# Four normalised row blocks made by ScalarE with scale and bias per token, the instruction orders found anew, no constant products

### Which function is being tuned?

```python
def _layernorm(x, axis=-1, eps=1e-05):
    m = jnp.mean(x, axis=axis, keepdims=True)
    v = jnp.var(x, axis=axis, keepdims=True)
    return (x - m) / jnp.sqrt(v + eps)
...
x = x + _layernorm(_L0_attn_ref(_layernorm(x), ...))   # stage 0: softmax attention, 16 heads of 64
x = x + _layernorm(_L0_ffn_ref(_layernorm(x), ...))    # stage 1: shared + 8 routed experts, top 2
x = x + _layernorm(_L1_attn_ref(_layernorm(x), ...))   # stage 2: gated linear attention, 16 heads of 8
x = x + _layernorm(_L1_ffn_ref(_layernorm(x), ...))    # stage 3: shared + 16 routed experts, top 2
```

```python
    Q, K, V = ((x @ W.T).reshape(B, L, H, d) for W in (Wq, Wk, Wv))
    KV = jnp.einsum('blhd,blhe->blhde', K, V)
    g = jax.nn.sigmoid(x.reshape(B, L, H, d) @ gw.T)
    log_c = jnp.clip(jnp.cumsum(jnp.log(g), axis=1), -30.0, 30.0)
    Gc = (jnp.exp(log_c) + 1e-06)[..., None]
    R = jax.nn.silu(K @ sw.T)[..., None]
    S = jnp.cumsum(KV * R / Gc, axis=1) * Gc
    out = jnp.einsum('blhd,blhde->blhe', Q, S).reshape(B, L, D) @ Wo.T
```

### What was edited?

For stages 2 and 3 and both sequences, `make_y` moves from VectorE to ScalarE. VectorE computes `y_shift = -mean * rstd` for both tiles in one small instruction (`make_y_shift`), and ScalarE then computes `x * rstd + y_shift` tile by tile, where VectorE computed `(x - mean) * rstd`. Stages 0 and 1 keep the form of before. `transpose_y` waits for another semaphore in those four cases, and `take_shift`, which writes `x` again, waits until ScalarE has read it. The calls of `keep` are gone. All lists of calls, the table of banks and the choice of engine for the kinds of work in `BY` are others than before, in all stages: the diff has some 400 changed lines of them, shown here only around the linear attention. Three of the placements by name: `make_y(3, 1)` stands in ScalarE's list among the `silus` and `b_copy` calls of the second experts, the table load for `exp` there now stands ahead of `yT_hi(3, 1)`, and the `take_shift` of one sequence moved from the end into the second experts.

```diff
+Y_BY_ACT = {(2, 0), (2, 1), (3, 0), (3, 1)}
+Y_PLACE = {k: sum((j in Y_BY_ACT) == (k in Y_BY_ACT) for j in list(Y_NO)[:i]) for i, k in enumerate(Y_NO)}
...
+        y_shift = sb("y_shift", [P, STREAMS, TT])
...
+        y_shift_ready, y_by_act = sem("y_shift_ready"), sem("y_by_act")
...
-            def keep(i):
-                pe.wait_ge(const_rest_loaded, 16)
-                b = take("keep", i, until=[])
-                pe.matmul(b[:, 0:P], c("ones"), c("tri"), start=True, stop=True)
...
                 for t in range(TT):
-                    pe.wait_ge(y_ready, TT * k + t + 1)
+                    pe.wait_ge(y_by_act if (stage, n) in Y_BY_ACT else y_ready, TT * Y_PLACE[stage, n] + t + 1)
                     ins = pe.transpose(tile(b, t), y[:, n, t, :], ident)
...
             transpose_back(2, 1)
-            keep(19)
-            keep(15)
-            lin_queries_across(0)
             lin_cross(0)
-            keep(14)
             lin_state(0, 0, 0)
-            keep(17)
             lin_state(0, 0, 1)
             lin_state(0, 1, 0)
+            lin_state(0, 1, 1)
             transpose_y(2, 1)
-            lin_state(0, 1, 1)
...
+            def make_y(stage, n):
+                act.wait_ge(y_shift_ready, Y_PLACE[stage, n] + 1)
+                for t in range(TT):
+                    act.activation(y[:, n, t, :], x[:, n, t, :], ACT.Identity, scale=rstd["y"][:, n, t:t + 1],
+                                   bias=y_shift[:, n, t:t + 1]).then_inc(y_by_act, 1)
...
             lin_qT_copy(0)
+            make_y(2, 1)
             yT_hi(2, 1)
...
             lin_qT_copy(1)
+            make_y(3, 0)
             lin_oT_copy(1)
             yT_copy(1, 0)
             yT_hi(3, 0)
             route_exp(0)
             silus(18)
             b_copy(18)
+            b_copy(19)
             silus(19)
-            b_copy(19)
             silus(20)
+            make_y(3, 1)
             b_copy(20)
             yT_copy(1, 1)
-            yT_hi(3, 1)
             exp_table()
             route_exp(1)
+            yT_hi(3, 1)
...
+            def make_y_shift(stage, n):
+                dve.wait_ge(rstd_ready, STAT_NO[stage, n, "y"] + 1)
+                dve.scalar_tensor_tensor(out=y_shift[:, n, :], in0=mean_var["y"][:, n, :, 0], scalar=-1.0, in1=rstd["y"][:, n, :],
+                                         op0=ALU.mult, op1=ALU.mult).then_inc(y_shift_ready, 1)
...
             def take_shift(n):
                 own.after("shift", 3, n)
+                if (3, n) in Y_BY_ACT:
+                    dve.wait_ge(y_by_act, TT * Y_PLACE[3, n] + TT)
```

More of the change, by code:

```diff
@@ L136 @@
[L136 to L147, removed]
@@ new lines @@
+BY = {("piece", 0): "dve", ("piece", 2): "dve", ("piece", 3): "dve", ("piece", 4): "dve", ("piece", 7): "dve",
+      ("piece", 13): "dve", ("piece", 19): "dve", ("piece", 22): "dve", ("piece", 24): "dve", ("h_hi", 3): "dve",
+      ("h_hi", 9): "dve", ("h_hi", 10): "dve", ("h_hi", 14): "dve", ("h_hi", 16): "dve", ("h_hi", 17): "dve",
+      ("h_hi", 18): "dve", ("h_lo", 0): "dve", ("h_lo", 3): "dve", ("h_lo", 4): "dve", ("h_lo", 5): "dve",
+      ("h_lo", 7): "dve", ("h_lo", 13): "dve", ("h_lo", 16): "dve", ("h_lo", 17): "dve", ("h_lo", 19): "dve",
+      ("h_lo", 21): "dve", ("h_lo", 25): "dve", ("fold", 1): "dve", ("fold", 3): "dve", ("outer", 0): "dve",
+      ("outer", 2): "dve", ("probs", 10): "dve", ("probs", 13): "dve", ("probs", 29): "dve", ("chunk", 0): "dve",
+      ("chunk", 3): "dve", ("chunk", 6): "dve", ("t", 1): "dve", ("t", 6): "dve", ("t", 11): "dve", ("t", 14): "dve",
+      ("t", 18): "dve", ("t", 20): "dve", ("t", 24): "dve", ("t", 29): "dve", ("t", 31): "dve", ("v", 0): "dve",
+      ("v", 2): "dve", ("v", 5): "dve", ("v", 6): "dve", ("w_hi", 1): "dve", ("w_hi", 4): "dve", ("w_hi", 5): "dve",
+      ("w_hi", 8): "dve", ("w_lo", 0): "dve", ("w_lo", 1): "dve", ("w_lo", 2): "dve", ("w_lo", 3): "dve",
+      ("w_lo", 4): "dve", ("w_lo", 6): "dve", ("w_lo", 8): "dve"}
@@ L821, in _ @@
             transpose_probs(23)
+            project_out(8)
+            project_qk(15)
+            transpose_probs(24)
             transpose_y(1, 0)
-            project_qk(15)
-            project_out(8)
-            transpose_probs(24)
-            project_out(9)
-            route(0, 0)
             mix(10)
             mix(11)
+            route(0, 0)
+            transpose_probs(25)
             scores(15)
-            transpose_probs(25)
+            project_out(9)
             transpose_probs(26)
+            project_out(10)
@@ L849, in _ @@
+            transpose_probs(28)
+            up_b(2)
+            gates_across(0, 0)
+            up_a(3)
+            transpose_probs(29)
+            transpose_probs(30)
+            project_out(12)
+            transpose_probs(31)
+            gate_map(1)
             up_b(3)
-            gate_map(1)
-            transpose_probs(30)
+            project_out(13)
+            mix(14)
             up_a(4)
-            transpose_probs(31)
+            mix(15)
+            up_b(4)
+            project_out(14)
@@ L869, in _ @@
             up_b(6)
-            gate_map(5)
+            up_a(7)
             down(1)
-            up_a(7)
+            fold_gate()
+            down(2)
             up_a(8)
-            down(2)
+            up_b(7)
+            down(3)
             gate_map(6)
-            down(3)
+            transpose_y(1, 1)
+            up_b(8)
             down(4)
-            up_b(7)
-            transpose_y(1, 1)
+            route(0, 1)
+            gate_map(7)
+            up_a(9)
             down(5)
-            gate_map(7)
@@ L898, in _ @@
             up_a(13)
+            transpose_back(2, 0)
+            gate_map(11)
+            gate_map(12)
             up_b(12)
             up_b(13)
+            down(9)
+            gate_map(13)
+            up_a(14)
             up_b(14)
-            gate_map(11)
+            gate_map(14)
             up_b(15)
-            up_a(14)
-            gate_map(12)
-            gate_map(13)
             up_a(15)
-            down(9)
+            up_a(16)
+            down(10)
             up_b(16)
-            gate_map(14)
@@ L911, in _ @@
-            up_a(16)
+            down(11)
             gate_map(15)
-            down(10)
+            gate_map(16)
+            down(12)
+            transpose_y(2, 0)
             up_a(17)
-            transpose_y(2, 0)
-            down(11)
-            gate_map(16)
             up_b(17)
@@ L1166, in _ @@
             w_hi(2)
+            w_hi(3)
             exps(0)
@@ L1169, in _ @@
             qk_hi(1)
-            v_copy(0, 0)
             qk_hi(2)
+            w_hi(7)
             exps(1)
             qk_hi(3)
+            v_copy(0, 1)
+            exps(2)
             t_copy(0)
-            exps(2)
+            qk_hi(4)
             exps(3)
@@ L1178, in _ @@
             exps(5)
-            qk_hi(4)
             exps(6)
+            o_hi(0)
+            t_copy(2)
+            t_copy(3)
             qk_hi(5)
             exps(7)
-            t_copy(3)
             qk_hi(6)
-            o_hi(0)
+            o_hi(1)
+            w_hi(9)
             t_copy(4)
@@ L1188, in _ @@
             exps(8)
-            o_hi(1)
             exps(9)
-            t_copy(6)
+            exps(10)
+            exps(11)
+            v_copy(0, 3)
             t_copy(7)
-            exps(10)
+            exps(12)
+            t_copy(8)
             yT_hi(0, 1)
-            exps(11)
-            exps(12)
             o_hi(2)
+            o_hi(3)
+            t_copy(9)
             split_chunk(1)
-            o_hi(3)
             qk_hi(7)
-            t_copy(8)
+            qk_hi(8)
+            split_chunk(2)
+            t_copy(10)
             exps(13)
-            qk_hi(8)
-            t_copy(10)
             o_hi(4)
+            v_copy(1, 0)
+            qk_hi(9)
             exps(14)
-            w_hi(9)
-            qk_hi(9)
-            t_copy(11)
-            t_copy(13)
             exps(15)
@@ L1214, in _ @@
             exps(17)
+            t_copy(12)
+            t_copy(13)
             exps(18)
-            t_copy(14)
+            t_copy(15)
             qk_hi(10)
+            o_hi(6)
+            qk_hi(11)
+            t_copy(16)
+            exps(19)
             split_chunk(4)
-            o_hi(6)
-            exps(19)
             o_hi(7)
-            qk_hi(11)
+            exps(20)
+            exps(21)
             qk_hi(12)
-            exps(20)
+            make_outT(1, 0)
             t_copy(17)
-            t_copy(18)
-            make_outT(1, 0)
-            exps(21)
             exps(22)
+            v_copy(1, 3)
             t_copy(19)
+            split_chunk(5)
             exps(23)
@@ L1233, in _ @@
             exps(24)
-            t_copy(20)
             qk_hi(13)
             qk_hi(14)
+            t_copy(21)
             o_hi(9)
             exps(25)
-            t_copy(21)
             t_copy(22)
             exps(26)
+            exps(27)
```

(260 more changed lines are left out.)

435 lines of the change are left out of this document (189 added, 246 removed), and 47 rows, old and new, of the table HOMES.

### Where does the old version spend its time?

How to read it: one execution, slowest core, us unless ns; L and a number is a source line. 1 busy time by engine, 2 the same in 40 slices (tenths; PEclk the granted TensorE clock), 3 DMA queues, 4 the chain that set the end, 5 groups by cost and what they waited for, 6 DMA issues and landing times.

```text
span 179.4 us, 4074 instructions; the slowest of 8 cores (178.6 to 179.4 us)
## 1 busy us (share of the span) xinstructions
PE 166.2 (93%) x1306; PEld 141.8 (79%) x1306; DVE 157.6 (88%) x492; ACT 118.0 (66%) x314; POOL 103.3 (58%) x137
## 2 busy tenths in 40 slices
PE   7789999999999999998999999999799898899980
PEld 6558868787798787797899999999557377889970
DVE  1389999989999999889669898999999969789995
ACT  2248999879958999993643464586123029999830
POOL 1227978987799756973436404760740724754761
PEclk9999999999999999999999999999999999999998
DMA  4896403034343001200000000000000000000002
GB/s 98 163 337 234 136 4 132 7 130 126 120 152 103 34 0 25 112 0 0 4 0 0 5 0 0 2 4 0 0 0 4 2 0 0 4 0 0 2 5 59
DMA packets 4165, 8.98 MB, mean 50 GB/s; under 512 B 432, under 2 KB 2096, under 8 KB 4144
## 3 DMA queue, kind: packets, MB, share of 16 engines
q1 hardware_dynamic: 3568, 8.45, 15.4%
q10 hardware_dynamic: 576, 0.26, 0.5%
HBM read 8.45 MB, written 0.26 MB: 49 GB/s over the span
## 4 chain that ended last, share of the span: by engine, by line
PE 70%; DVE 11%; ACT 5%; DMA 4%; issue 4%; POOL 2%; SPq 0%; POOLq 0%; DVEq 0%
PE bank L178 19%; PE bank L173 11%; PE bank L574 9%; PE bank L561 8%; PE bank L543 7%; PE bank L661 5%; DMA raw<-in_w_qkv 4%; PE bank L669 3%; PE bank L717 2%; ACT b_part L1091 1%; DVE stats L1556 1%; ACT L1081 1%; ACT silu L1081 1%; DVE kv L1929 1%; PE bank L647 1%
## 5 line engine op out<-in xcount | busy, mean ns | idle before, releaser
L1405 POOL TENSOR_SCALAR probs<-probs,inv_sum 128x256 f32<-128x256 f32 x60 | 31.2, 537 | 9.0 <-DVE inv_sum L1677 9.0
L173 PE MATMUL bank<-yT_hi,up_hi 128*128 128x256 f32 x108 | 31.6, 293 | 0.9 <-DVE h L1853 0.7
L1043 ACT ACTIVATE probs<-bank,neg_max 128x256 f32<-128x256 f32 x64 | 30.1, 487 | 3.2 <-DVE neg_max L1672 2.9
L178 PE MATMUL bank<-yT_lo,up_hi 128*128 128x256 f32 x108 | 30.2, 280 | 0.6 <-DVE yT_lo L1586 0.6
L178 PE MATMUL bank<-yT_hi,up_lo 128*128 128x256 f32 x108 | 30.1, 279 | 0.0
L1424 POOL TENSOR_TENSOR hw_lo<-h,hw_hi 128x512 fp32r<-128x512 f32 (+1 forms) x16 | 18.1, 1144 | 10.8 <-ACT hw_hi L1156 7.0
L173 PEld LDWEIGHTS bank<-yT_hi,up_hi 128*128 128x128 f32 x108 | 20.3, 188 | 2.2 <-DVE h L1853 0.9
L1672 DVE TENSOR_REDUCE neg_max<-bank 128x2 f32<-128x512 f32 x32 | 21.4, 676 | 0.0
L178 PEld LDWEIGHTS bank<-yT_lo,up_hi 128*128 128x128 f32 x108 | 20.3, 188 | 0.8 <-DVE yT_lo L1586 0.8
L178 PEld LDWEIGHTS bank<-yT_hi,up_lo 128*128 128x128 f32 x108 | 20.3, 188 | 0.0
L1379 POOL TENSOR_TENSOR rstd_branch<-var_eps,const 128x2 f32<-128x2 f32 x8 | 6.2, 776 | 22.7 <-DVE var_eps L1565 22.7
(11 more groups left out here) (218 smaller groups left out, 501.8 us busy)
## 6 DMA issues: line engine op xcount, KB each, us to landing
raw<-in_w SPq DMA_DIRECT2D x9, 576.0 KB, 4.0
raw<-in_w_qkv SPq DMA_DIRECT2D x4, 256.0 KB, 8.2
raw<-in_w_out SPq DMA_DIRECT2D x1, 512.0 KB, 8.5
small<-in_small SPq DMA_DIRECT2D x1, 431.0 KB, 8.6
raw<-in_w_qkv SPq DMA_DIRECT2D x2, 192.0 KB, 8.0
const<-in_const SPq DMA_DIRECT2D x1, 269.0 KB, 8.6
x<-in_x SPq DMA_DIRECT2D x2, 128.0 KB, 5.6
out<-x SPq DMA_DIRECT2D x2, 64.0 KB, 1.6
```

The lines of the kernel that those rows point to most:

```text
L173: pe.matmul(out, wh, xh, start=start, stop=False)
L178: ins = pe.matmul(out, lhs, rhs, start=False, stop=(stop and i == 1))
L1043: ins = act.activation(probs[:, u % 4, q * N:(q + 1) * N], at("score", u)[:, q * N:(q + 1) * N], ACT.Exp, bias=neg_max[:, u % 4, q:q + 1], ...
L1405: ins = pool.tensor_scalar(v, v, inv_sum[:, u % 4, q:q + 1], 1.0, ALU.mult, ALU.mult)
```

### What were the times without the change?

| | |
|---|---|
| time, median of 3 runs | 181.59 us (181.51 to 182.04) |
| the profiled execution's own time | 181.2 us |
| its span on the slowest core, and on all cores | 179.4 us, 178.6 to 179.4 us |
| mean granted TensorE clock of the cores | 0.991 to 0.999 |
| TensorE busy | 166.2 us (93%) |
| VectorE busy | 157.6 us (88%) |
| ScalarE busy | 118.0 us (66%) |
| GpSimd busy | 103.3 us (58%) |

### What was expected?

The prediction took VectorE to set the pace around the linear attention. Its terms, 0.86 - 0.2 - 0.3 + 0.2, gave about 0.6 us gained, with new orders 1 us either way: 181.0 us, range 179.2 to 182.8.

### Faster or slower?

The edit cost 2.2% of the run time.

The changed kernel takes 185.45 us (median of 4, 185.23 to 186.43) against 181.60 us (181.51 to 182.04): slower by 2.2%, ratio 1.0216 with a 95% interval of 1.0199 to 1.0233. All cores end later, and not alike.

What follows compares the result with a forecast made beforehand.

Steps and rivals of the forecast that it cites:

- the moved rows: Four row normalisations of stages 2 and 3 moved to ScalarE: 0.86 us freed, less 0.2 and 0.3 us.
- the new orders: Changed call orders in the other stages: unknown sign, sized at 1 us either way.
- strongest way to a slower end: Linear attention without constant products: TensorE idles longer, clock drops to 1.2 GHz for a few us, 183.0 us; slower 0.27.
- TensorE time that could be given back: Twelve constant records, some 0.11 to 0.2 us each, mostly in waiting time: removal gains 0.2 us.
- ScalarE's pass: Row normalisation on ScalarE: two tiles take about what VectorE's did, 0.28 us a tile, overlapping.
- the hand-over: Rows to transpose: about 0.2 us later each; half shows where other VectorE work fills the time, minus 0.2 us.
- VectorE's freed time: Linear attention, VectorE's bound: 0.43 us freed by each of two make_y calls, 0.86 us together.
- the first row block: make_y(2, 0) in the first experts, where TensorE is busy throughout: frees nothing that ends last.
- the sum: Whole kernel: 0.86 - 0.2 - 0.3 + 0.2, about 0.6 us gained.
- the two row blocks in VectorE's bound: The next two make_y calls, in the linear attention: 0.86 us freed, minus 0.2 us for later hand-overs.
- The fourth row block in ScalarE's full stretch: make_y(3, 1): 0.5 us into ScalarE's stretch busy 3.96 of 4 us, 0.43 us off slack VectorE: plus 0.3 us.

### Why was the prediction wrong?

The forecast was 181.0 us, a gain of 0.6 us, in a range of 179.2 to 182.8; the kernel took 185.45 us. The loss of 3.85 us has two parts. About 1.5 us is TensorE's clock, and a run isolates it. The other 2.35 us stay when the clock is repaired: the kernel then takes 183.90 us, which is still outside the range. They come from the moved rows and the new orders together, for which the prediction had 0.36 us of gain (rows) and 1 us of either sign (orders).

**The largest single cause: TensorE's clock, about 1.5 us, shown.** The change takes away the constant products that filled TensorE's waits in the linear attention, and it moves one such product in the opening from behind the first projection to ahead of the first transpose. In the waits that opened, the granted clock falls from 2.4 to 1.2 GHz for a few us on some cores: at 130 us behind 3 us in which TensorE worked 1.40 us, and at 11.5 us behind 2.5 us in which it worked 1.47 us. With the six products alone put back the first stretch vanished, the second was there on one core of the profiled execution, and the median did not move (185.59 us). With the opening's product moved back as well no core had either, and the kernel took 183.90 us (183.61 to 184.15). Other cores worked as little in the same places (1.41 of 3 us on one of the six that kept the full clock at 130 us, 1.48 of 2.5 us on one that kept it at 11.5 us), so the products are shown to prevent the fall, and what picks the cores isn't shown. The prediction named this as its strongest way to a slower end, at 183.0 us, and gave it, with all other ways to slower, 0.27. It was wrong in weight, and it saw one of the two places. It took the constant products for TensorE time that could be given back (0.2 us, from 0.11 to 0.2 us a record, where the row that it cites has 0.27 us): taken alone from the kernel before, they gave back nothing on the cores that kept their clock (172.7 us from the first transpose to the end in both), and the kernel took 182.36 us, 0.6 us more than the kernel before on the same chip. The Trainium skill, "TensorE: Matmul & The Clock Gate", section "What's actually happening", says that the gate sets the share of clock pulses by how busy TensorE has been, with 1.2 GHz as the half rate; the traces agree where the clock fell (granted 0.52 behind the idle stretch) and with the constant products back (1.00).

**ScalarE's pass was under-sized.** The prediction took 0.28 us a tile from a plain copy of the same shape and concluded that ScalarE would be about as quick as VectorE. With scale and bias per token, and read from SBUF where the copy reads PSUM, a tile takes 0.49 us, and two tiles 0.88 us against VectorE's 0.60. With the small product ahead of it the hand-over grows by 0.47 us (0.64 to 1.11 us from the inverse deviation to the rows), and not by 0.2. The Trainium skill, "ScalarE: Activation LUTs", section "What ACT_TABLE_LOAD costs", states 186 ns plus 0.833 ns per element for an activation with immediates and about 93 ns for each operand that is a pointer per partition. Worked out from that page, an estimate: 186 + 107 + 186 = 479 ns with two such operands and 293 ns with none; this case's trace agrees within 7%, with 488 to 498 and 274 to 278 ns.

**VectorE's freed time did not become 0.86 us.** That VectorE sets the pace in the linear attention was right: 2.96 of 3 us busy before and after. That its freed time would show was not. To see where it went, split the time at one instruction: "early" runs from the first transpose to the transpose of sequence 1's result of the first experts, "late" from there to the end, each read from the traces as the median over the cores without a stretch at half clock in it. With the orders of before, ScalarE's rows alone cost 2.07 us in the late part (55.25, on the two cores without a stretch, against 53.18 us) and brought new stretches at half clock at 150 to 157 us; the whole took 186.42 us. They cost 0.46 us in the early part too, where only the first row block lies, which the prediction took to free nothing and cost nothing. With the new orders, ScalarE's rows and the constant products back, the late part is 54.24 us, 1.06 us above the kernel before. The same orders with VectorE's rows took 186.06 us. Rows and orders are a pair, and the sum added them as if they were independent:

| without the stretches at half clock, us | early | late |
|---|---|---|
| old orders, VectorE's rows (the kernel before) | 119.49 | 53.18 |
| old orders, ScalarE's rows | 119.95 | 55.25 |
| new orders, ScalarE's rows (the change, constant products back) | 120.27 | 54.24 |
| new orders, VectorE's rows (constant products back) | 121.79 | 55.13 |

The 1.06 us, by the starts of the transposes of the row blocks in the same traces: 0.52 us are lost up to that of `make_y(2, 1)`, 0.16 us won from there to that of `make_y(3, 0)`, 0.51 us lost up to that of `make_y(3, 1)`, and 0.21 us behind it. So the two row blocks in VectorE's bound, which the sum had at 0.66 us gained (0.86 less 0.2), come with 0.36 us lost, and in the old orders, where only the rows were moved, with 0.83 us lost.

**The new orders and the rest of the 2.35 us.** Of the 2.35 us that remain with the constant products back (183.90 against 181.55 us for the kernel before on the same chip), 0.78 us lie in the early part and 1.06 us in the late part; the last 0.5 us are the start (first transpose at a median of 6.88 us against 6.29, where kernels with the same opening differ by 0.5 us, 6.29 to 6.76) and the choice of the slowest core. The 0.78 us are read from the traces only and hold the first row block as well, which cost 0.46 us in the old orders. Kernels joined from one half of each lost 1.7 us or more at the seam, so no run isolates the early orders: what they cost by themselves stays open. How far a third set of orders for ScalarE's rows would bring the last 1.06 us back stays open too.

**The fourth row block in ScalarE's full stretch** was sized at 0.5 us moved into 3.96 of 4 us busy, and at 0.43 us taken from a VectorE with slack. It is 0.92 us, into a stretch that stays full (3.97 of 4 us from its start), and VectorE's slack there shrinks (3.60 of 4 us busy, where it was 2.98). The kernel with the constant products back loses 0.51 us between the transposes of the third and the fourth block, where the sum had 0.3; what of it is this block's own wasn't isolated.

### What carries over to other kernels?

Work of constants in TensorE's waits is not waste until a run says so: take it out alone and look at every core's granted clock, since with eight cores one that falls is enough, and a first repair may only show the next weak place (185.59 us with one of two repaired, 183.90 with both). Size a ScalarE pass from a row with the same kinds of operands and the same source memory, not the same shape alone. And when work moves from one engine to another, the fixed lists have to be judged together with it: either placement in the other's lists was 2 us or more slower than in its own.

### What was not expected of the hardware?

- A stretch at half clock comes on some cores and not on others of the same kernel in the same execution (2 of 8 in the profiled one, four or five in others), though their TensorE had worked as little just before: 1.40 of 3 us on a core that lost the clock, 1.41 on one that kept it. It cost 1.2 us on a core at 130 us (175.7 against 174.5 us from the first transpose to the end) and 2.1 us at 11.5 us (176.6); why it costs more there isn't shown.
- A VectorE row operation from SBUF that ran beside a GpSimd operation took 1.68 us for two tiles in place of 0.60. The Trainium skill, "SBUF — State Buffer", section "Who interferes with whom", says that both engines share a port pair, that a VectorE `tensor_scalar` can take it, and that whoever comes second waits for the other's whole instruction. That agrees with the rows: on core 3 GpSimd ran from 117.21 to 118.49 us and VectorE's second tile from 118.49 to 118.88; on core 0 the tile that began 0.16 us ahead of GpSimd's operation took its usual 0.34 us, and the one that began 0.10 us behind it 1.30 us. ScalarE's rows in the same place ran beside the same GpSimd operation in 0.88 us. That this is part of why the new orders do better with ScalarE's rows is likely, and no run isolates it.
